# Moving the product of a sparse layer's factors to the first phase, and reordering the head of the last phase, in a four-layer kernel

**Profile.** The page is one execution under the profiler, slowest core; times in us unless marked ns, Lnnn a source line. Parts: engine busy times, 40 slices in busy tenths (PEclk is TensorE's granted clock), DMA queues, the critical chain, the costliest instruction groups (busy, mean ns, idle before and its releaser), DMA issues. The chain is left out here.

```text
span 1391.2 us, 19987 instructions
## 1 busy us (share of the span) xinstructions
PE 1243.8 (89%) x7018; PEld 889.7 (64%) x7019; DVE 829.4 (60%) x1636; ACT 636.7 (46%) x1174; POOL 306.1 (22%) x328
## 2 busy tenths in 40 slices
PE   5489999999899897479998899988999999999997
PEld 4345555555453576356665587876887787787886
DVE  5577677777684675512222446477676846846644
ACT  2235556566566443223333235365454653645433
POOL 3213233233222222212221012023012411301100
PEclk9889999999999898599999999999999999999999
DMA  4231311312443044664443555236434423222231
GB/s 168 77 95 44 112 31 52 104 44 68 134 136 103 24 182 182 228 217 145 149 151 124 196 170 189 73 97 200 168 127 139 142 69 107 83 98 77 86 141 38
DMA packets 89554, 165.90 MB, mean 119 GB/s; under 512 B 10672, under 2 KB 51152, under 8 KB 87152
## 3 DMA queue, kind: packets, MB, share of 16 engines
q1 hardware_dynamic: 83136, 143.90, 30.8%
q0 software_dynamic: 6320, 20.71, 5.2%
HBM read 117.13 MB, written 47.19 MB: 118 GB/s over the span
## 5 line engine op out<-in xcount | busy, mean ns | idle before, releaser
L443 DVE TENSOR_REDUCE row_max<-ps_banks 128x1 f32<-128x512 f32 (+3 forms) x352 | 214.3, 637 | 73.5 <-PE ps_banks L599 71.4
L319 ACT ACTIVATE weightsT<-ps_banks 128x512 f32<-128x512 f32 (+1 forms) x352 | 183.0, 563 | 123.1 <-PE ps_banks L617 121.5
L598 PE MATMUL ps_banks<-k_stack,q_stack 96*128 96x256 bf16 (+3 forms) x512 | 140.2, 308 | 19.1 <-DMA k_stack<-k_stack 17.7
L617 PE MATMUL ps_banks<-q_stack,k_stack 98*128 98x256 bf16 (+3 forms) x512 | 129.9, 306 | 12.5 <-DMA q_stack<-maxT 7.8
L248 POOL TENSOR_SCALAR_AFFINE_SELECT weightsT<-weightsT 128x512 f32<-128x512 f32 x128 | 79.9, 636 | 235.6 <-ACT weightsT L319 235.6
L79 PE MATMUL ps_gate<-xc,gate_up_h 128*128 128x512 f32 x240 | 97.2, 405 | 13.5 <-DVE gate_up_l L1565 7.8
L1525 ACT CAST act_h<-act 128x512 fp32r<-128x512 f32 x60 | 37.1, 619 | 150.5 <-DVE act L1681 150.5
L1205 PE MATMUL slot_ps_g<-experts,slot_xT 128*128 x376 | 97.1, 403 | 7.6 <-issue 1.7
L599 PE MATMUL ps_banks<-causal,ident 128*128 128x128 bf16 x512 | 101.1, 223 | 0.0
L1681 DVE TENSOR_TENSOR act<-silu,ps_up 128x512 f32<-128x512 f32 x60 | 40.9, 681 | 98.1 <-issue 65.9
L79 PE MATMUL ps_up<-xc,gate_up_h 128*128 128x512 f32 x240 | 97.1, 405 | 1.7 <-DVE act L1681 1.7
(11 more groups left out here) (247 smaller groups left out, 2633.2 us busy)
## 6 DMA issues: line engine op xcount, KB each, us to landing
slot_y<-slot_y SPq DMA_DIRECT2D x47, 256.0 KB, 2.9
raw_g<-folded_g SPq DMA_DIRECT2D x17, 512.0 KB, 3.2
xc<-xnT SPq DMA_DIRECT2D x8, 1024.0 KB, 8.1
wo_raw<-folded_g SPq DMA_DIRECT2D x16, 512.0 KB, 3.4
experts<-in_experts SPq DMA_DIRECT2D x10, 756.0 KB, 4.5
q_parts<-qkT_parts SPq DMA_DIRECT2D x48, 128.0 KB
q_stack<-q_parts SPq DMA_DIRECT2D x32, 192.0 KB
experts<-in_experts SPq DMA_DIRECT2D x2, 2364.0 KB, 10.8
```

Source lines behind the costliest of these rows:

```text
L319: nc.scalar.activation(weights(n, j)[:, hs[0]:hs[-1] + 1, 0:w], scoreT_bank(n, r)[:, 0:len(hs) * w].rearrange("p (h n) -> p h n", n=w), AC ...
L443: nc.vector.tensor_reduce(row_max[n % 2][:, at:at + (len(hs) - 1) * TPB + 1:TPB], score_bank(n, k)[:, 0:len(hs) * w].rearrange("p (h n) -> ...
L598: nc.tensor.matmul(out[:, o * w:(o + 1) * w], qs[n % BUF][0:KS, h, i * P:(i + 1) * P], ks[n % BUF][0:KS, 0:w], start=True, stop=False)
L617: last = nc.tensor.matmul(scoreT_bank(n, r)[:, o * w:(o + 1) * w], ks[n % BUF][0:KM, j * P:(j + 1) * P], qs[n % BUF][0:KM, h, j * P:T], st ...
```

**Starting point.**

| what | value |
| --- | --- |
| median of 3 runs | 1393.39 us (1393.06 to 1394.26) |
| profiled execution, its own time | 1392.89 us |
| span of its trace | 1391.2 us |
| PE busy in the span | 1243.8 us (89%) |
| DVE busy | 829.4 us (60%) |
| ACT busy | 636.7 us (46%) |
| DMA moved | 165.90 MB, mean 119 GB/s |

**Task.**

```python
x = x + _layernorm(_L0_attn_ref(_layernorm(x), Wq, Wk, Wv, Wo))
x = x + _layernorm(_L0_ffn_ref(_layernorm(x), gate_w, w_gate_up, w_down, shared_w_gate_up, shared_w_down))
x = x + _layernorm(_L1_attn_ref(_layernorm(x), w1, w2, b2, sparse_mask))
x = x + _layernorm(_L1_ffn_ref(_layernorm(x), gate_w, up_w, down_w, gate_a, gate_b, up_a, up_b, down_a, down_b))

def _L1_attn_ref(x, w1, w2, b2, sparse_mask):
    attn = jnp.einsum('ds,td->st', w1, w2) * sparse_mask      # 512 x 512, from weights alone
    y = jnp.einsum('bds,st->bdt', x, attn) + b2
    return jax.nn.gelu(y, approximate=False)
```

**Modification.** The product of w1 and w2 leaves the last phase. In the first phase the two factors are loaded behind x, into parts of the accumulator that are free by then; TensorE multiplies them after the last projected tile and ahead of the first scores, in PSUM banks of the opening; ScalarE copies the four blocks out, and SP stores them to HBM after the loads of the first three head groups. VectorE's first normalization of the attention waits until that store is done. The expert phase loads the stored product (1 MB) where it loaded the two factors (2 MB). In the last phase the mask, the high and low parts of the masked product and the split of the low-rank factor come after steps 1, 2 and 3; the transfers are issued in another order (the unit of step 2 ahead of the low-rank factor, the second window of activations last); the load of ScalarE's function table is gone; and the wait for the last stored expert rows moves from the end of the expert phase to SP and GpSimd in the last phase. The diff leaves out the declarations of semaphores.

```diff
--- before.py
+++ after.py
@@ -123,6 +123,7 @@
             opening.append(("kv", t))
             if t:
                 opening += [("rq", t - 1), ("rk", t - 1)]
+        opening += [("w12", j) for j in range(KD)]
         for i, key in enumerate(opening):
             use(key, i % 8)
         opened = dict(last_in)
@@ -168,6 +169,7 @@
         stats, mv = sb("a_stats", [P, NT, 6]), sb("a_mv", [P, NT, 2])
         dev, rstd = sb("a_dev", [P, NT]), sb("a_rstd", [P, NT])
         w_raw = m.acc[:, TPB:TPB + KD * QKV // D, :].rearrange("p t d -> p (t d)").rearrange("p (k n) -> p k n", k=KD)
+        w1, w2, w12 = (m.acc[:, lo:lo + KD, :] for lo in (TPB, 2 * TPB, 0))
         side = m.acc[:, NT - TPB:NT, :].rearrange("p t d -> p (t d)")
         by_cos, by_sin, rest = (side[:, i * QK:(i + 1) * QK] for i in range(3))
         ps = ctx.enter_context(nc.psum_tensor("ps_banks", [P, 8, 512], F32))
@@ -215,9 +217,14 @@
                 sp.dma_start(w_raw[:, :, lo:hi], src.rearrange("(k p) n -> p k n", p=P)).then_inc(s.qkv_w_in, 16)
             sp.dma_start(rope[:], dram.rope.rearrange("(t p) a d -> p t a d", p=P)).then_inc(s.rope_in, 16)
             sp.dma_start(m.x[:, TPB:NT, :], dram.x[T:NB * T, :].rearrange("(t p) d -> p t d", p=P)).then_inc(s.x_in, 16)
+            sp.wait_ge(s.qkv_wl, 2)
+            for dst, src in ((w1, dram.w1), (w2, dram.w2T)):
+                sp.dma_start(dst, src.rearrange("(k p) n -> p k n", p=P)).then_inc(s.w12_in, 16)
             store_parts(0)
             for n in range(3):
                 load(n)
+            sp.wait_ge(s.w12_kept, KD)
+            sp.dma_start(dram.w12.rearrange("p (k n) -> p k n", k=KD), w12).then_inc(s.w12_out, 16)
             maxima(0)
             sp.dma_start(m.wo_raw[:], dram.woT.rearrange("(k p) n -> p k n", p=P)).then_inc(s.wo_in, 16)
             sp.wait_ge(s.const, CONSTANTS)
@@ -349,6 +356,9 @@
                 if t == 0:
                     deviation(TPB, OPENING)
             deviation(OPENING, NT)
+            for j in range(KD):
+                a.wait_ge(s.w12_done, j + 1)
+                nc.scalar.copy(w12[:, j, :], bank("w12", j)).then_inc(s.w12_kept, 1)
             part_high(OPENING - 1)
             part_mid(OPENING - 1)
             nc.scalar.preload_act_table(ACT.Exp)
@@ -457,6 +467,8 @@
                 v.wait_ge(s.ctxT_done, n + 1)
                 turned = bank("ctx", n).rearrange("p (i h c) -> p i h c", i=TPB, h=G)
                 nc.vector.reciprocal(rden[n % 2][:], turned[:, :, :, DH]).then_inc(s.rden, 1)
+                if n == 0:
+                    v.wait_ge(s.w12_out, 16)
                 v.wait_ge(s.rden, n + 1)
                 nc.vector.tensor_tensor(m.acc[:, c * TPB:(c + 1) * TPB, g * (G * DH):(g + 1) * (G * DH)].rearrange("p i (h d) -> p i h d", d=DH),
                                         turned[:, :, :, 0:DH], rden[n % 2][:].unsqueeze(3).to_broadcast([P, TPB, G, DH]), ALU.mult).then_inc(s.ctx_ready, 1)
@@ -555,6 +567,8 @@
                     pe.wait_ge(s.maxT_ready, i + 1)
                 if kind == "ctx":
                     pe.wait_ge(s.ctx_ready, i + 1)
+                if kind == "w12":
+                    pe.wait_ge(s.w12_kept, i + 1)
 
             def spare(*key):
                 if places[key][1] is not None:
@@ -649,6 +663,12 @@
                 product(t, "kv", D, QKV, s.kv_done)
                 if t:
                     turn_rotated(t - 1)
+            pe.wait_ge(s.w12_in, 32)
+            for j in range(KD):
+                spare("w12", j)
+                for i in range(KD):
+                    last = nc.tensor.matmul(bank("w12", j), w1[:, i, j * P:(j + 1) * P], w2[:, i, :], start=i == 0, stop=i == KD - 1)
+                last.then_inc(s.w12_done, 1)
             for k in range(RA):
                 scores(0, k)
             turn_rotated(OPENING - 1)
@@ -1021,14 +1041,11 @@
             sp.wait_ge(s.slot_turned, 2)
             for h in range(2):
                 sp.dma_start(m.xc[:, 0, h].rearrange("p k n -> p (k n)").bitcast(F32), dram.xnT[h, :, 0]).then_inc(s.xc_in[0], 16)
-            for dst, src in ((m.w1, dram.w1), (m.w2, dram.w2T)):
-                sp.dma_start(dst, src.rearrange("(k p) n -> p k n", p=P)).then_inc(s.w12_in, 16)
+            sp.dma_start(m.w12, dram.w12.rearrange("p (k n) -> p k n", k=KD)).then_inc(s.product_in, 16)
             sp.dma_start(m.mask, dram.mask.rearrange("(k p) n -> p k n", p=P)).then_inc(s.mask_in, 16)
             for i in range(TILES):
                 sp.wait_ge(s.slot_y, i + 1)
                 sp.dma_start(dram.slot_y[i * P:(i + 1) * P, :], y[i % 2][:]).then_inc(s.y_out[i % 2], 16)
-            for b in range(2):
-                sp.wait_ge(s.y_out[b], 16 * ((TILES + 1 - b) // 2))
 
         @block.gpsimd
         def _(pool):
@@ -1369,15 +1386,17 @@
                 sp.wait_ge(s.out_sum, c * TPB + TPB)
                 sp.dma_start(dram.out[c * T:(c + 1) * T, :].rearrange("(t p) d -> p t d", p=P), m.x[:, c * TPB:(c + 1) * TPB, :]).then_inc(s.stored, 16)
 
+            for b in range(2):
+                sp.wait_ge(s.y_out[b], 16 * ((TILES + 1 - b) // 2))
             load_gate_up(1)
             load_down(1)
-            load_xc(1)
+            sp.wait_ge(s.split_gl, 1)
+            load_gate_up(2)
             sp.dma_start(a_raw[:], dram.lora_shared).then_inc(s.lora_in, 16)
             sp.dma_start(b2[:], dram.b2.to_broadcast([P, D])).then_inc(s.b2_in, 16)
             load_lora(0)
             load_lora(1)
-            sp.wait_ge(s.split_gl, 1)
-            load_gate_up(2)
+            load_xc(1)
             for k in range(UNIT_STEPS):
                 if k + 3 < UNIT_STEPS:
                     sp.wait_ge(s.split_gl, k + 2)
@@ -1424,6 +1443,8 @@
                     nc.gpsimd.indirect_dma_start(pairs[:, t, :], None, dram.slot_y[:, :],
                                                  bass.IndirectOffsetOnAxis(ap=m.pair_at[:, pair:pair + 1], axis=0)).then_inc(s.pair_in[r], 16)
 
+            for b in range(2):
+                pool.wait_ge(s.y_out[b], 16 * ((TILES + 1 - b) // 2))
             gather(0, 0)
             for k in range(UNIT_STEPS):
                 if mixing(k, 0) is not None:
@@ -1538,15 +1559,16 @@
                 if final_chunk(k) is not None:
                     deviation(norms["final", final_chunk(k)])
 
-            nc.scalar.preload_act_table(ACT.Silu)
             split_gate_up(0)
-            a.wait_ge(s.lora_in, 16)
-            nc.scalar.copy(a_split[:], a_raw[:]).then_inc(s.lora_ah, 1)
-            for j in range(KD):
-                a.wait_ge(s.w_masked, j + 1)
-                nc.scalar.copy(ah[:, j, :], masked[:, j, :]).then_inc(s.w_high, 1)
             for k in range(UNIT_STEPS):
                 step(k)
+                if k == 1:
+                    a.wait_ge(s.lora_in, 16)
+                    nc.scalar.copy(a_split[:], a_raw[:]).then_inc(s.lora_ah, 1)
+                if k == 2:
+                    for j in range(KD):
+                        a.wait_ge(s.w_masked, j + 1)
+                        nc.scalar.copy(ah[:, j, :], masked[:, j, :]).then_inc(s.w_high, 1)
             nc.scalar.preload_act_table(ACT.Sqrt)
             c = NB - 1
             for t in range(TPB):
@@ -1696,19 +1718,22 @@
                 late_steps(k)
 
             split_gate_up(0)
-            v.wait_ge(s.mask_in, 16)
-            for j in range(KD):
-                v.wait_ge(s.w_product, j + 1)
-                nc.vector.tensor_tensor(masked[:, j, :], ps_d[:, j, :], m.mask[:, j, :], ALU.mult).then_inc(s.w_masked, 1)
-            low = slice(GROUP, 2 * GROUP)
-            v.wait_ge(s.lora_ah, 1)
-            nc.vector.tensor_tensor(a_split[low], a_raw[low], a_split[low], ALU.subtract).then_inc(s.lora_al, 1)
-            for j in range(KD):
-                v.wait_ge(s.w_high, j + 1)
-                nc.vector.tensor_tensor(al[:, j, :], masked[:, j, :], ah[:, j, :], ALU.subtract).then_inc(s.w_low, 1)
-            v.wait_ge(s.b2_in, 16)
             for k in range(UNIT_STEPS):
                 step(k)
+                if k == 1:
+                    v.wait_ge(s.product_in, 16)
+                    v.wait_ge(s.mask_in, 16)
+                    for j in range(KD):
+                        nc.vector.tensor_tensor(masked[:, j, :], m.w12[:, j, :], m.mask[:, j, :], ALU.mult).then_inc(s.w_masked, 1)
+                if k == 2:
+                    low = slice(GROUP, 2 * GROUP)
+                    v.wait_ge(s.lora_ah, 1)
+                    nc.vector.tensor_tensor(a_split[low], a_raw[low], a_split[low], ALU.subtract).then_inc(s.lora_al, 1)
+                if k == 3:
+                    for j in range(KD):
+                        v.wait_ge(s.w_high, j + 1)
+                        nc.vector.tensor_tensor(al[:, j, :], masked[:, j, :], ah[:, j, :], ALU.subtract).then_inc(s.w_low, 1)
+                    v.wait_ge(s.b2_in, 16)
 
             def tail_moments(t):
                 v.wait_ge(s.down_done, (UNIT_STEPS - 1) * TPB + t + 1)
@@ -1786,8 +1811,6 @@
```

(15 more changed lines are left out.)

**Forecast.** TensorE was taken as bound at the last phase's head by its product, then by a chain off the engine. 1393.4 less 19 us gave 1374.4, rounded to 1374 us, 8 times in 10 between 1370 and 1380.

**Effect.** Run time went down by 1.3%.

The changed kernel took 1376.49 us (median of 4 runs, 1367.05 to 1379.36) against 1393.22 us for the kernel before, a ratio of 0.9868 with a 95% interval of 0.9826 to 0.9911. The profiled execution took 1367.05 us, with a span of 1365.3 us; it was the fastest of the four, 9 us under their median. A second set of 4 runs, on another occasion and beside the experiments, gave 1372.43 us against 1394.73 us, a ratio of 0.9847 (0.9821 to 0.9874). The gain is thus some 17 to 22 us.

What follows compares the result with a forecast made beforehand.

Steps and rivals of the forecast that it cites:

- a chain off the engine: Last phase's head: low-rank factor's 14.67 us transfer delayed ScalarE and VectorE, so step 1's weights came late, idling TensorE 4.29 us.
- step 1's up half 19 us earlier: Last phase's head: step 1's up half starts at 773.9 instead of 792.88, its gate at full clock.
- The start of step 0: Last phase's head: step 0 starts at about 763.0, behind only its own split, the phase beginning some 1.7 us earlier.
- Step 0 was taken as 8.1 us: Last phase's head: first half of step 0 at slow clock, 5.3 us, second at full clock, 2.8 us.
- the product fits TensorE's wait for the stored keys: First phase: the product's 15.40 us fits in TensorE's 17.68 us wait, about 2 us to spare, nothing counted lost.
- The forecast's other way: First keys held up, the whole 15.4 us reappears; late weight loads in steps 1 to 3 cost 6 us: about 1396; slower 0.03.
- The warmer clock that was hoped for: First phase: the product ahead of the first scores may leave TensorE a warmer clock for them, giving some tenths.
- they find room there: Last phase, steps 1 to 3: the returning masking and splits fall on engines with room; no cost counted.

**Why the prediction was right, and where its steps missed.**

1. **The main cause.** The last phase goes through 60 steps on TensorE, each with a gate, an up and a down half of products, and a step needs its weights split into a high and a low part by ScalarE and VectorE. Its head is counted here from the last copy of an expert tile's result to ScalarE's silu of step 5. The forecast had TensorE bound there first by its own product and then by a chain off the engine, and that was so. The two ran side by side: TensorE's product of the factors (15.40 us), and on the other engines the wait for the low-rank factor's transfer (14.67 us) with the splits behind it, which held up the weights of step 1 until 787.56. Both had to go. With the product moved to the first phase and the head in its old order, TensorE idled 14.08 us for step 1's weights instead, the head stayed at 66.3 us (66.5 before) and the kernel took 1390.4 us against 1394.7; with the head in its new order and the product left there, the head took 56.4 us and the kernel 1385.0; with both, the head took 46.5 and 47.0 us in two traces, and the kernel 1376.5 and 1372.4 us in two sets of runs. The parts alone shorten the head by 0.2 and 10.1 us, together by 19.5 to 20.0. Of the 10.1 us of the new order, 4.3 are TensorE's idle time ahead of step 1; 2.4 are step 1's gate half, which ran at a granted clock of 0.50, the lower of its two levels, for nearly all of its 5.16 us behind that idle time and at 1.00 without it (2.72 us); 1.7 are a shorter idle time where the phase begins (3.27 to 1.60 us), and 1.4 the product, which then ran at 1.00 from its start (13.97 us and not 15.40). With the product gone too, step 0 alone takes 7.1 us where product and step 0 took 19.3, less 2.3 us by which it waits longer for its own split (3.92 us and not 1.60): 9.9 us more.

2. **The size at the head.** The forecast put step 1's up half 19 us earlier. Counted from the last expert copy, so that the expert phase is left out, it came 19.9 us earlier (33.58 to 13.67 us). The start of step 0 was forecast at 3.9 us after that copy (763.0 less 759.14) and measured at 3.9 (759.25 less 755.37). What had made step 1 late was the order in which ScalarE and VectorE came to their work, not their load: with the product moved and the old order kept, ScalarE idled 15.50 us for the low-rank factor and VectorE idled 13.29 us at the same place, and ScalarE rounded step 1's weights only then, 21.3 us after their transfer was issued (764.81 to 786.11); in the changed kernel it was 4.1 us (758.09 to 762.15). The Trainium skill, TensorE: Matmul & The Clock Gate, section Architectural detail: the array is 16× 32×32, not 1× 128×128, says that the queues of ScalarE and VectorE are strictly first in, first out; the late rounding agrees with it. The new order also issues the low-rank factor's transfer ahead of the 2 MB of the second window and drops a load of ScalarE's function table (1.28 us); what each of these is worth alone was not measured.

3. **A term mis-sized.** Step 0 was taken as 8.1 us, with its whole gate half at the slow clock. It took 7.1 us (759.25 to 766.32): in the trace the matmuls before 762.4 follow one another every 0.43 us and those after it every 0.23, so the clock rose within the gate half. The granted clock, at 0.50 behind an idle 3.92 us, is 0.98 to 1.00 from there on.

4. **A step that was missing.** The forecast counted nothing in the expert phase, although the diff replaces two loads of 1 MB by one. The phase became 3.9 us shorter (170.0 to 166.1), because the store of the first expert rows stands in the transfer queue behind those loads and a buffer waits for it: 10.73 us before, 6.68 after, and 11.28 with a load of 1 MB put back, which brought the phase to 170.6 us. Over all six traces the wait was 6.7 to 7.5 us and the phase 166.1 to 166.8 with 2 MB of the sparse layer's loads ahead of that store, and 9.4 to 11.3 and 169.1 to 170.6 with 3 MB. The Trainium skill, DMA: Bandwidth & Descriptors, section Queues, rings and completion order, says that each DMA engine consumes the descriptors of a ring in order; these waits agree with that.

5. **The first phase.** It was forecast that the product fits TensorE's wait for the stored keys, with 2 us to spare. It does: it took 13.90 us of a wait of 17.68 and not the 15.40 of the last phase, as it ran at a granted clock of 1.00 throughout, and 3.79 us were left; the first scores came at 72.26 us against 72.82. The forecast's other way, the product's time coming back here, did not occur. That nothing at all is lost is less sure: in the three other traces with the moved product the first score came at 72.33 to 73.02 us, in the one other without it at 70.84. To the first expert copy the four traces with the moved product took 589.3 to 594.8 us (mean 592.2), the two without it 589.1 and 592.8 (mean 591.0), so that a loss of about 1 us would not show. The warmer clock that was hoped for lasted two scores in this trace (the third took 0.49 and the next 0.61 us, as the first one did before the change, at the slow clock); in the three others the first score was already slow.

6. **The work put back in steps 1 to 3.** The masking and splits of the sparse layer's matrix and the low-rank factor now stand in steps 1 to 3, and it was forecast that they find room there. They did, barely, and what made it narrow was a transfer and not the engines' load: step 3's weights are now queued behind the 2 MB of the second window of activations, and ScalarE waits for them ahead of step 2's silu. The timeline of the changed kernel:

```profile
779.71 1.05 ACT L1484 CAST gate_up_h<-raw_g 128x1024 fp32r<-128x1024 f32 x1 [4.96 <-DMA raw_g<-in_moe_gate_up]
...
780.79 1.23 DVE L1587 TENSOR_TENSOR gate_up_l<-raw_g,gate_up_h 128x1024 fp32r<-128x1024 f32 x1 [4.29 <-ACT gate_up_h L1484]
781.18 0.59 ACT L1533 ACTIVATE silu<-ps_gate 128x512 f32<-128x512 f32 x1
...
782.64 0.39 PE L79 MATMUL ps_gate<-xc,gate_up_h 128*128 128x512 f32 x1
```

ScalarE idles 4.96 us for the transfer, yet the low part is ready at 782.02 (780.79 and 1.23) and TensorE takes it at 782.64 without a stop: 0.6 us of slack. In the second trace of the same kernel the slack was gone, and TensorE stopped for 0.30 us:

```profile
784.45 0.50 PE L79 MATMUL ps_gate<-xc,gate_up_h 128*128 128x512 f32 x1 [0.30 <-DVE gate_up_l L1587]
```

The slow place is made good within two steps: in the first trace the silu of step 2 comes only 19.9 us earlier than before (801.12 to 781.18) and that of step 4 again 23.7 (817.43 to 793.72).

7. **The total.** In the first pair of traces the stretches sum to 20.0 (head), 3.9 (experts), 2.2 (after step 5) and -0.2 (start), 25.9 us; in the second trace of the changed kernel to 19.5, 3.8, -0.9 and -1.5, 20.9 us. The forecast of 1374 us lies between the two medians, 1372.4 and 1376.5. That it lies so near is in part luck: it left out the 3.9 us of the experts and some 1 us of step 0, and it also left out a loss of the opposite sign. Head and experts gave 23.3 to 23.9 us in the traces, while the medians fell by 22.3 and 16.7 us. Of these missing 1 to 7 us the second trace shows 2.4, in the first stretch (1.5 us) and after step 5 (0.9 us), within what these stretches vary by across all kernels; their cause stays open.

**What to carry to other kernels.**

When an engine waits at a phase's head, follow its chain and look for a second one of like length beside it: here the product (15.4 us) and the chain of the low-rank factor and the splits ran side by side, and removing the first alone gave 0.2 us, the second alone 10, and both 20. On engines that work in order, put what is needed eleven steps later behind what is needed next, and do the same for the transfers of one queue: a bulk load ahead of a small store or of the next weights is paid by whoever waits for the small one. Work moved into a wait costs little as long as it ends before what ends the wait, as 13.90 us of product did in a wait of 17.68.

**What the runs showed of the hardware that was not expected.**

One megabyte more or less ahead of a 256 KB store in the same transfer queue moved the wait for that store by 3.5 us in the mean of three traces each (6.68, 6.78 and 7.48 us against 10.73, 9.39 and 11.28), which is some 300 GB/s; the profile's slices from 588 to 604 us before the change show 332 to 423 GB/s in all. Single pairs of traces differ by 1.9 to 4.6 us, so it is not shown that these bytes moved more slowly than the rest. And 14 us of matmuls at a granted clock of 1.00 did not keep the clock up over the idle time behind them: after an idle 3.79 us the first scores still took 0.39 us and the fourth 0.61, at 0.50, and in three other traces, after 4.21, 4.39 and 4.52 us, the first score already took 0.61. The clock, and not only the idle time, makes a wait at a phase's head dear: step 1's idle 4.29 us before the change cost another 2.4 us in the gate half behind it (5.16 us against 2.72).
